# The experts' weight memory lent to earlier stages; weight split, blanks and tables moved into the span steps

## The edit

Scratch of the earlier stages (gathered rows, totals, bases, edge weights and others) is laid into the memory that later holds two experts' weights (`Arena`). The split of the weights becomes a step "piece" in the order of the spans: ScalarE rounds, VectorE takes the rest in place, SyncE stores and loads; one buffer serves all pieces. Indices of the gathers get a ring of seven. The blanks (five tiles of them per expert instead of one), the tables and the load of the first expert's weights are issued in the spans' stage; the last span's scatter waits for the blanks. The experts' rings of rows and results grow from 5 and 3 to 6 and 4. The edge weights are laid out with the bases innermost.

```diff
-RING = 4
+RING, SLOT_RING = 4, 7
...
+PIECES_FROM = math.ceil(2 * PIECE / (BASES * GROUP))
...
+PAD_ROWS = 5 * P
...
+class Arena:
+
+
+    def __init__(self, tensor):
+        self.tensor, self.used = tensor, 0
+
+    def begin(self, at):
+        self.used = at
+
+    def lend(self, shape, dt=F32):
+        size = math.prod(shape[1:])
+        part = self.tensor[:, self.used:self.used + size]
+        self.used += size
+        if dt != F32:
+            part = part.bitcast(dt)
+        names = "abcd"[:len(shape) - 1]
+        return part.rearrange(f"p ({' '.join(names)}) -> p {' '.join(names)}", **dict(zip(names[1:], shape[2:])))
...
-                    nc.vector.scalar_tensor_tensor(edge_weight[:, b, :], same[:, :], comp[:, r * BASES + b:r * BASES + b + 1], edge_weight[:, b, :],
+                    nc.vector.scalar_tensor_tensor(edge_weight[:, :, b], same[:, :], comp[:, r * BASES + b:r * BASES + b + 1], edge_weight[:, :, b],
...
+    "piece": [("act", 0.55), ("dve", 0.72)],
     "late_pick": [("dve", 3.5)], "late_ranks": [("pe", 0.65)], "late_slots": [("dve", 1.3)],
 }
-HOP, GATHER, LANDING = 0.1, 6.25, 2.5
+HOP, GATHER, LANDING, PIECE_MOVES = 0.1, 6.25, 2.5, 7.0
...
+    pieces = [("piece", c) for c in range(NE * PIECES)]
...
+        elif name == "piece":
+            before = ("piece", at[0] - 1) if at[0] else ("hot", PIECES_FROM)
+            return PIECE_MOVES + done[before] if before in done else None
...
-    streams = [ahead, sums, mixing, main]
+    streams = [ahead, sums, mixing, pieces, main]
...
-        weights_place, basis_place = edge_weight[:, :, :].rearrange("p b g -> p (b g)"), basis[:, :, :, :].rearrange("p k b c -> p (k b c)")
-        piece_raw, piece_hi, piece_lo = ([place[:, (first + s) * PIECE:(first + s + 1) * PIECE] for s in range(2)]
-                                         for place, first in ((weights_place, 0), (weights_place, 2), (basis_place, 0)))
+        blank = rows[:, :, :, :].rearrange("p s e c -> p (s e c)")[:, (TILES - SPAN) * TAGGED:(TILES - SPAN + 1) * TAGGED]
+
+        pieces_place = edge_weight[:, :, :].rearrange("p g b -> p (g b)")[:, 0:2 * PIECE]
+        piece_raw, piece_lo, piece_hi = pieces_place[:, 0:PIECE], pieces_place[:, 0:PIECE].bitcast(F32R), pieces_place[:, PIECE:2 * PIECE].bitcast(F32R)
+        routes, pad_rows = arena.lend([P, ROUTES]), m.sb("pad_rows", [P, NE], I32)
...
-            for g in range(RING, GROUPS):
-                s = g % RING
-                sp.wait_ge(gathered[s], g // RING * (16 * GROUP))
-                sp.dma_start(slots[s][:, :], t["src_T"][:, g * GROUP:(g + 1) * GROUP]).then_inc(slot_filled[s], 16)
-            sp.wait_ge(summed, GROUPS)
+            def load_slots(g):
+
+                before = g - SLOT_RING
+                sp.wait_ge(gathered[before % RING], (before // RING + 1) * (16 * GROUP))
+                sp.dma_start(slots[g % SLOT_RING][:, :], t["src_T"][:, g * GROUP:(g + 1) * GROUP]).then_inc(slot_filled[g % SLOT_RING], 16)
...
             def load_piece(c):
                 e, i = divmod(c, PIECES)
-                if c >= 2:
-                    sp.wait_ge(piece_split, c - 1)
-                sp.dma_start(piece_raw[c % 2], t["expert_weights"][e, :, i * PIECE:(i + 1) * PIECE]).then_inc(piece_loaded[c % 2], 16)
+                if c:
+                    sp.wait_ge(piece_stored, 32 * c)
+                sp.dma_start(piece_raw, t["expert_weights"][e, :, i * PIECE:(i + 1) * PIECE]).then_inc(piece_loaded, 16)
 
             def store_piece(c):
                 e, i = divmod(c, PIECES)
                 sp.wait_ge(piece_split, c + 1)
                 for part, piece in enumerate((piece_hi, piece_lo)):
-                    sp.dma_start(keep["split_weights"][e, :, part, i * PIECE:(i + 1) * PIECE], piece[c % 2]).then_inc(piece_stored[c % 2], 16)
+                    sp.dma_start(keep["split_weights"][e, :, part, i * PIECE:(i + 1) * PIECE], piece.bitcast(F32)).then_inc(piece_stored, 16)
+                if c + 1 < NE * PIECES:
+                    load_piece(c + 1)
+
+            def pad_experts():
+
+                sp.wait_ge(blank_ready, 1)
+                sp.dma_start(keep["expert_rows"][DUMP:SLOTS, :].rearrange("(b p) c -> p b c", p=P),
+                             blank.unsqueeze(1).to_broadcast([P, NE - 1, TAGGED])).then_inc(padded, 16)
+                sp.wait_ge(pads_ready, 1)
+                for e in range(NE):
+                    at = sp.value_load(pad_rows[0:1, e:e + 1], min_val=0, max_val=SLOTS - PAD_ROWS)
+                    sp.dma_start(keep["expert_rows"][bass.ds(at, PAD_ROWS), :].rearrange("(b p) c -> p b c", p=P),
+                                 blank.unsqueeze(1).to_broadcast([P, PAD_ROWS // P, TAGGED])).then_inc(padded, 16)
+
+            def load_first():
+
+                sp.wait_ge(padded, 16 * (NE + 1))
+                sp.wait_ge(early_scattered, 16 * PICKS * (TILES - SPAN))
+                sp.wait_ge(cleared_totals, TILES)
+                sp.dma_start(keep["weights"][:, 0:2 * EXPERT_COLS].bitcast(F32), keep["split_weights"][0].rearrange("p a n -> p (a n)")).then_inc(keep["first_loaded"], 16)
...
+            for what, *at in ORDER:
+                if what == "hot" and at[0] == PIECES_FROM:
+                    sp.wait_ge(hot_ready, PIECES_FROM)
+                    load_piece(0)
+                if what == "sum" and at[0] + SLOT_RING < GROUPS:
+                    load_slots(at[0] + SLOT_RING)
+                elif what == "piece":
+                    store_piece(*at)
+            sp.wait_ge(piece_stored, 32 * NE * PIECES)
+            sp.wait_ge(summed, GROUPS)
             reload(0, 0, SPANS - 2)
-            sp.wait_ge(agg_done, TILES)
-            for c in range(2):
-                load_piece(c)
-            for c in range(NE * PIECES):
-                store_piece(c)
-                if c + 2 < NE * PIECES:
-                    load_piece(c + 2)
             reload(1, SPANS - 2, SPANS - 1)
+            pad_experts()
+            load_first()
             for j in range(SPANS):
                 store_residual(j)
...
-            def split_piece(c):
-                s = c % 2
-                pool.wait_ge(piece_loaded[s], 16 * (c // 2 + 1))
-                if c >= 2:
-                    pool.wait_ge(piece_stored[s], 32 * (c // 2))
-                nc.gpsimd.tensor_copy(piece_hi[s].bitcast(F32R), piece_raw[s]).then_inc(piece_rounded, 1)
-                pool.wait_ge(piece_rounded, c + 1)
-                nc.gpsimd.tensor_tensor(piece_lo[s].bitcast(F32R), piece_raw[s], piece_hi[s], ALU.subtract).then_inc(piece_split, 1)
-
+            pool.wait_ge(summed, GROUPS)
+            nc.gpsimd.memset(blank[:, 0:TOKEN], 0.0)
+            nc.gpsimd.memset(blank[:, TOKEN:PICKED], float(PADDED))
+            nc.gpsimd.memset(blank[:, PICKED:TAGGED], 0.0).then_inc(blank_ready, 1)
             for j in range(SPANS):
-                if j == SPANS - 2:
-                    for c in range(NE * PIECES):
-                        split_piece(c)
                 pool.wait_ge(slots_ready, j + 1)
                 if j < SPANS - 1:
                     pool.wait_ge(rows_back[0 if j < SPANS - 2 else 1], 16)
+                else:
+                    pool.wait_ge(padded, 16 * (NE + 1))
...
+            def round_piece(c):
+                act.wait_ge(piece_loaded, 16 * (c + 1))
+                nc.scalar.activation(piece_hi, piece_raw, ACT.Copy).then_inc(piece_rounded, 1)
...
-                                        edge_weight[:, :, cols].rearrange("p b e -> p e b").unsqueeze(3).to_broadcast([P, GROUP, BASES, WINDOW]),
+                                        edge_weight[:, cols, :].unsqueeze(3).to_broadcast([P, GROUP, BASES, WINDOW]),
                                         ALU.mult).then_inc(hot_ready, 1)
+
+            def rest_of_piece(c):
+                dve.wait_ge(piece_rounded, c + 1)
+                nc.vector.tensor_tensor(piece_lo, piece_raw, piece_hi.bitcast(F32), ALU.subtract).then_inc(piece_split, 1)
...
+                if j == SPANS - 2:
+                    nc.vector.tensor_copy(pad_rows[:, :], filled[:, :]).then_inc(pads_ready, 1)
...
+            dve.wait_ge(turned, SPAN_HEADS)
+            before = routes[:, BEFORE:BEFORE + NE * NE].rearrange("p (a b) -> p a b", b=NE)
+            then(nc.vector.tensor_tensor(growth[:, :], filled[:, :], routes[:, EXPERT_ROW:EXPERT_ROW + NE], ALU.subtract))
...
-X_RING, Y_RING = 5, 3
...
+X_RING, Y_RING = 6, 4
...
-            load(0)
+
+            sp.sem_inc(down_done, 1)
+            sp.wait_ge(keep["first_loaded"], 16)
+            sp.sem_inc(weights_ready, 1)
+            for n in range(X_RING // 2):
+                sp.wait_ge(x_loaded[n], 16)
             load(1)
-            sp.sem_inc(down_done, 1)
-            for e in range(NE):
-                if e == 1:
-                    sp.wait_ge(tables_ready, 1)
+            for e in range(1, NE):
                 if e >= 2:
 
```

(91 more changed lines are left out.)

61 lines of the change are left out of this document (16 added, 45 removed).

## What the kernel has to compute

```python
xn = layernorm(x)
W = einsum('rb,bio->rio', comp, basis)                 # 8 relations of 4 bases
agg = segment_sum(einsum('ni,rio->nro', xn, W)[src, types], dst, 2500)
x = x + agg + xn @ loop_weight + bias + linear_attention(xn) @ Wproj.T + bproj
z = layernorm(x)
# causal attention: 4 query heads, 2 key heads, 64 wide, rotary positions
z2 = z + attention(rmsnorm(z) * ln1_w) @ wo.T
flat = rmsnorm(z2) * ln2_w
probs = softmax(flat @ router_w.T)                     # 8 experts
tp, ti = top_k(probs, 2); tp = tp / (tp.sum() + 1e-9)
out = sum over e of weight_e * ((silu(flat @ w1[e].T) * (flat @ w3[e].T)) @ w2[e].T)   # 682 hidden
x = x + z2 + out
```

## Baseline

| | |
|---|---|
| time, median of 3 | 1732.38 us (1731.78 to 1740.26) |
| profiled execution's own time | 1740.69 us, span 1739.0 us |
| busy: PE, DVE, ACT, POOL | 82%, 48%, 22%, 51% |
| 170 to 1000 us: busy PE, DVE, ACT, POOL; DMA share | 719, 439, 132, 583 of 830 us; 0.35 |
| 1100 to 1280 us: the same | 164, 86, 57, 101 of 180 us; 0.83 |
| 1310 to 1370 us: the same | 7.6, 6.2, 2.5, 8.1 of 60 us; 0.58 |
| 1370 to 1739 us: the same | 330, 129, 116, 101 of 369 us; 0.35 |
| first transfers of the experts' stage are issued at | 1324.10 us |
| first matrix product with expert weights | 1363.06 us |

### Its profile

One profiled execution on the slowest core, in us unless ns is written; L12 is line 12 of the kernel. 1 busy time (PEld: TensorE's weight loads), 2 busy tenths in 40 slices (PEclk: granted clock), 3 DMA queues, 4 the chain that ended last, 5 costly groups with the idle time before them and its releaser, 6 DMA issues. The chain is left out here.

```text
span 1739.0 us, 25047 instructions
## 1 busy us (share of the span) xinstructions
PE 1432.1 (82%) x8020; PEld 1165.6 (67%) x8020; DVE 830.6 (48%) x2261; ACT 391.0 (22%) x924; POOL 880.2 (51%) x901
## 2 busy tenths in 40 slices
PE   2886887788868899899998999799970689898987
PEld 1665776766766677667776554455540688898987
DVE  5765444554454557566565445555421233333332
ACT  2330110011001211122220333133230233332332
POOL 2303777777777777776775015555531122222332
PEclk9888999799989999899998898799885799999999
DMA  6102433333333343333332023888855344444321
GB/s 209 49 1 76 122 105 109 104 101 104 112 103 100 104 114 105 102 100 102 104 101 79 1 77 124 266 270 269 270 170 231 68 130 137 131 120 146 106 62 19
DMA packets 108815, 208.74 MB, mean 120 GB/s; under 512 B 36224, under 2 KB 59024, under 8 KB 107664
## 3 DMA queue, kind: packets, MB, share of 16 engines
q0 software_dynamic: 40944, 98.72, 21.0%
q1 hardware_dynamic: 57488, 98.73, 16.8%
q10 hardware_dynamic: 10256, 9.64, 1.9%
HBM read 152.34 MB, written 55.72 MB: 120 GB/s over the span
## 5 line engine op out<-in xcount | busy, mean ns | idle before, releaser
L888 POOL DMA_INDIRECT nodes_rows<-xn_rows,nodes_slot x605 | 597.4, 987 | 276.6 <-issue 174.3
L1050 PE MATMUL spans_psum_sum<-spans_hot,nodes_rows 128*128 128x128 f32 x2500 | 326.8, 289 | 54.6 <-DMA nodes_rows<-xn_rows,nodes_slot 44.5
L1050 PEld LDWEIGHTS spans_psum_sum<-spans_hot,nodes_rows 128*128 128x128 f32 x2500 | 314.6, 204 | 75.8 <-DMA nodes_rows<-xn_rows,nodes_slot 52.9
L1195 PE MATMUL spans_psum_y<-spans_probs,spans_v 128*65 128x512 f32 x480 | 232.2, 566 | 4.3 <-ACT spans_y_T L992 3.0
L1589 POOL DMA_INDIRECT out<-experts_y_row,experts_token x47 | 74.6, 1588 | 268.8 <-ACT experts_y_row L1641 205.7
L983 ACT ACTIVATE spans_probs<-spans_psum_score 128x512 f32<-128x512 f32 x240 | 129.9, 543 | 304.7 <-PE spans_psum_score L1184 217.8
L1687 PE MATMUL experts_psum_up<-experts_weights,experts_x_hi 128*128 x752 | 194.7, 343 | 1.2 <-DVE experts_x_lo L1764 1.2
L1415 DVE TENSOR_REDUCE spans_neg<-spans_psum_max 128x1 f32<-128x512 f32 (+2 forms) x240 | 140.7, 620 | 58.1 <-PE spans_psum_max L1162 35.9
L1183 PE MATMUL spans_psum_score<-spans_q_both,spans_k_hi 128*128 128x512 f32 x240 | 148.2, 618 | 8.8 <-ACT spans_q_max L987 8.8
L1280 DVE TENSOR_TENSOR nodes_totals<-nodes_totals,spans_psum_sum 128x256 f32 x125 | 52.7, 422 | 189.6 <-PE spans_psum_sum L1050 187.7
L1687 PEld LDWEIGHTS experts_psum_up<-experts_weights,experts_x_hi 128*128 128x128 f32 x752 | 133.9, 201 | 1.6 <-issue 1.6
(11 more groups left out here) (244 smaller groups left out, 2310.9 us busy)
## 6 DMA issues: line engine op xcount, KB each, us to landing
experts_weights<-split_weights SPq DMA_DIRECT2D x8, 4264.0 KB, 13.9
nodes_edge_weight<-expert_weights SPq DMA_DIRECT2D x64, 266.5 KB, 3.3
split_weights<-nodes_edge_weight SPq DMA_DIRECT2D x64, 266.5 KB, 2.3
split_weights<-nodes_basis SPq DMA_DIRECT2D x64, 266.5 KB, 3.1
nodes_rows<-xn_rows,nodes_slot POOLq DMA_INDIRECT x625, 2.8
experts_x_row<-expert_rows POOLq DMA_DIRECT2D x47, 130.5 KB, 3.4
xn_rows<-kept_q_all SPq DMA_DIRECT2D x4, 640.0 KB, 3.9
token_rows<-spans_late_h ACTq DMA_DIRECT2D x4, 512.0 KB, 3.2
```

The source lines that it names most:

```text
L888: pool.indirect_dma_start(out=rows[:, s, e, :], out_offset=None, in_=keep["xn_rows"], in_offset=bass.IndirectOffsetOnAxis(ap=slots[s][:, e ...
L1050: ins = nc.tensor.matmul(p_sum[:, k * P:(k + 1) * P], rows[:, s, e, k * P:(k + 1) * P], hot[:, g % 2, e, :, :].rearrange("p b w -> p (b w) ...
L1195: nc.tensor.matmul(p_y[0:HD + 1, start:BANK], v[:, m % NKV, i, :], probs[:, i % 2, start:BANK], start=i == 0, stop=i == span_steps(j) - 1) ...
```

## Measured

Run time went down by 2.5%.

The kernel takes 1688.84 us (median; 1687.52 to 1694.99) against 1732.08 us for the kernel before beside it: the ratio is 0.9752, 95% interval 0.9709 to 0.9794. The profiled execution spans 1686.7 us for 1739.0.

What follows compares the result with a forecast made beforehand. The prediction took the kernel as bound by TensorE wherever it has data, so a change pays only where TensorE stands still. Seam, experts and pieces sum to 1732.4 - 34 - 26 + 8 = 1680 us, range 1654 to 1708.

Steps and rivals of the forecast that it cites:

- The seam: Between last span and experts: blanks, tables and first weights move into the spans, so the first row load starts earlier; 34 us less.
- The experts: Experts' stage: a sixth row buffer gives about 7 us more lead, covering six waits for rows (28.5 us); 26 us less.
- The pieces: Among the span steps: 64 weight pieces move from GpSimd to ScalarE and VectorE, mostly in gaps; 8 us more with their traffic.
- The strongest way to the other side: In the spans: late piece transfers stop ScalarE and VectorE, then PE; with 80 us of piece work fully exposed, 1753 us.

## Afterwards

### Why the prediction was right in the sum, though three of its terms were off

The prediction was 1680 us, in a range of 1654 to 1708; the kernel takes 1688.84. The kernel became faster for two reasons: a shorter seam between spans and experts (33.4 us less in the traces) and an experts' stage in which TensorE no longer waits (44.2 us less). A slower first stage (24.4 us more) took part of it back. The errors of the prediction nearly cancelled: 18 us too little for the experts and 7 us too much for the weight pieces against 24 us in the first stage that it had not priced. That the sum came within 9 us of the measured time is luck to that extent.

- **The seam, forecast at 34 us less: right, 33.4.** The step read that the blanks, issued one after another, held the first load of expert rows, and that this load would start when the stage opens. It does: the load is issued 8.9 us behind the last scatter of rows instead of 42.2, and from the last slots to the first expert product it is 22.8 us for 56.2. What held the seam was more than the blanks: with the blanks alone put back into the experts' stage the first product comes 34.8 us behind the last slots, with the loads of the first two experts' weights alone put back 31.3 us, so they add 12.0 and 8.5 us, 20.5 of the 33.4. The rest is put down to the two running together, which no run of the changed kernel tried: the eight blank transfers take 8.90 us to issue without the weights and took 26.46 us beside 8.5 MB of them. In the kernel before the tables waited 14.2 us for their input beside the same traffic, but they were ready at 1343.1 us, before the last blanks were issued (until 1352.4 us) and the first load of rows (1358.7 us). So the blanks came last there; what the tables would cost by themselves was not tried.
- **The experts, forecast at 26 us less: the mechanism right, the size too small, 44.2.** The step priced the six waits for rows as time standing still, to be covered by one more row buffer, and took nothing for the clock behind them. The waits did go. With the rings put back to five rows and three results alone, the kernel took 1734.13 us, the waits came back (30.7 us), and the stage took 375.4 us for 331.7, 43.7 more; 13.0 us of it are products that take longer (333.9 us for 320.9). The granted clock in the middle of the stage is 0.93 with the waits and 1.00 without; behind one wait of 4.25 us a pair of products took 0.77 to 0.92 us for 0.48, and 0.48 again further on. The granted clock is 0.66 over the ten us around that wait and 1.00 in the stretches beside them: behind the wait TensorE runs at the lower of its two levels (1.2 for 2.4 GHz). The Trainium skill has the pattern in "TensorE: Matmul & The Clock Gate", section "HAM oscillation — how this bites in real kernels": a loop that waits for a transfer in each round drops the clock in each round. The trace agrees, with those 0.77 us, though only six of 47 rounds wait here. What the prediction did not ask is why there are six: each wait ends 13 to 15 us behind the issue of the next expert's weights, whose 4.26 MB land in 13.9 us, and the rows issued beside them come late. The deeper ring does not remove that (with it, too, rows land in up to 12.3 us); it covers it.
- **The layout of the edge weights, not priced at all: 24 us lost.** The prediction named three places where the change acts and left the first stage out, though the diff turns the weights' layout round there and the profile showed the updates on VectorE ahead of the rows that TensorE waits for. With the bases innermost an update reads and writes every fourth element and takes 1355 ns for 866; 32 of them are 15.6 us. The layout alone, in the kernel before, takes the kernel to 1760.05 us and delays the first edge sum by 24.0 us. In the changed kernel TensorE stands still 15.7 us longer in this stage than before. The remaining 8.7 us are its products, which take 93.8 us for 85.1 with the granted clock at 0.83 for 0.88: longer waits, and a lower clock behind them. The other way round, with the updates contiguous again in the changed kernel, the first edge sum comes at 150.6 us for 171.8, and the kernel takes 1673.9 us (0.9618 of before, against 0.9752 for the change as it is).
- **The pieces, forecast at 8 us more: 0.9.** The step estimated the 64 pieces (eight for each expert) at 0.55 us on ScalarE and 0.7 us on VectorE each, mostly in gaps; its row for ScalarE was an activation that writes the attention's probabilities, not a copy. They took 0.65 and 0.71 us, and the spans 1160.4 us for 1159.5. With the split back on GpSimd alone they took 1160.1 us. The 0.9 us is a balance and not the cost of the pieces: TensorE stood still 156.3 us in the spans for 149.9, and its products took 1004.1 us for 1009.6, while the order of steps was another too. What the move gains lies elsewhere: with the late split the blanks and the first weights came too late, the seam took 36.0 us for 22.8, and the kernel 1702.62 us. The strongest way to the other side, both engines held up by late transfers until all 80 us of piece work were exposed (1753 us; its terms give 1752.4), did not come about: ScalarE did stand 108.9 us in 32 waits for pieces, but the length of TensorE's stretch did not show it.

One thing stays open. With the updates contiguous again, 9.7 us of the 21.2 us won ahead of the spans were lost within them in the profiled execution, 7.2 of them in products that took longer and by no wait that stands out. The ratios to the kernel before show some 23 us kept, the times as they stand 14.9 us.

### What to carry to other kernels

A wait in a loop of matrix products costs its length and what the clock loses behind it; here 28.5 to 30.7 us of waits cost about 44. When a layout is turned round for one reader, every writer of it has to be priced with its new stride, even in a stage the change is not about. Small transfers at the start of a stage should be looked at together with the large ones beside them: each alone added 12.0 or 8.5 us, and both together with the tables had cost 33.

### What the runs showed of the hardware

- An update of 128 x 625 float32 on VectorE takes 866 ns with contiguous operands and 1355 ns when the accumulator is read and written at every fourth element, 0.78 ns more per element; a copy of as many elements with only its output strided so takes 723 ns. The Trainium skill, "SBUF — State Buffer", section "Door 1: The DMA port swizzle", notes that accesses to the same 16-byte line run at full rate and that each step to a new line pays a penalty; four float32 are 16 bytes. The trace agrees on the penalty, with 1355 ns for 866; the section also gives four float32 as how far one can stride for free, and a step of four was not free here. A product that reads the same weights with each of them repeated over 32 elements takes 827 ns in either layout, so the layout by itself does not slow an instruction; the pattern in which it reads or writes does.
- Eight transfers of 130 KB each were issued by ScalarE in 8.90 us when no weights were under way (DMA share 0.59 from 1348 to 1358 us of that run) and in 26.46 us beside two transfers of 4.26 MB issued by SyncE (0.97 from 1324 to 1353 us).
- The pieces' transfers (64 loads and 128 stores of 266.5 KB, from 493 us on, in large part beside the gathers) raised the DMA share between 500 and 960 us from 0.36 to 0.55 and the sums' waits for gathers did not grow (44.5 and 41.1 us). The sums were also spread over 888 us for 807, so this does not show that the traffic would cost nothing beside sums as dense as before.
- With two experts' weights resident in turn, the load of the next one (4.26 MB, landing in 13.9 us) goes with late small transfers beside it: rows of 130 KB land in 3.5 us in the median and in up to 12.4 us, and each of TensorE's six waits ends 13.1 to 14.7 us behind the issue of such a load.
